# Second attention: the keys' low parts on GpSimd, and half of the in-band copies on ScalarE

### Which function is being tuned?

```python
scale = DIM_HEAD ** (-0.5)
q = hidden_states @ Wq
k, v = jnp.split(hidden_states @ Wkv, 2, axis=-1)
q, k, v = (_heads_to_batch(t, HEADS) for t in (q, k, v))
scores = jnp.einsum('bid,bjd->bij', q, k) * scale
probs = jax.nn.softmax(scores, axis=2)          # no causal mask here
out = jnp.einsum('bij,bjd->bid', probs, v)
return _batch_to_heads(out, HEADS) @ Wo + bo
```

### Which lines change?

The key pieces take the way of the query pieces: ScalarE copies each out of PSUM to the one SBUF buffer, and GpSimd subtracts the high part. Of the four in-band copies of a quad two stay on GpSimd; the other two go to ScalarE, one behind each of the exponentials of units 1 and 2 past the next quad's first. The readers wait on both counters.

```diff
     def low_on_pool(self, n):
-        return self.KEYS <= n < self.QK
+        return n < self.QK
...
-        band_kept = sem("band_kept")
+        band_kept, band_kept_act = sem("band_kept"), sem("band_kept_act")
...
# TensorE, ahead of the product with the values; VectorE, ahead of a quad's first transpose
-                        pe.wait_ge(band_kept, 4 * (m + 1))
+                        pe.wait_ge(band_kept, 2 * (m + 1))
+                        pe.wait_ge(band_kept_act, 2 * (m + 1))
...
-                    dve.wait_ge(band_kept, 4 * (before + 1))
+                    dve.wait_ge(band_kept, 2 * (before + 1))
+                    dve.wait_ge(band_kept_act, 2 * (before + 1))
...
# ScalarE
+            def keep_band(m, a):
+                act.wait_ge(turned_ready, QUAD * (m + 1))
+                if m >= plan.RING:
+                    act.wait_ge(values_done, (m - plan.RING) // L1_PER + 1)
+                nc.scalar.activation(in_place(m, a, a), as_turned(m, a, a), ACT.Copy).then_inc(band_kept_act, 1)
...
             for u in range(plan.END):
                 if u + 1 < U:
                     exponentials(u + 1)
+                if QUAD <= u < U + QUAD and u % QUAD < 2:
+                    keep_band(u // QUAD - 1, 2 + u % QUAD)
...
# GpSimd
-                for a in range(4):
+                for a in (0, 1):
                     nc.gpsimd.tensor_copy(in_place(m, a, a), as_turned(m, a, a)).then_inc(band_kept, 1)
-                pool.wait_ge(band_kept, 4 * (m + 1))
+                pool.wait_ge(band_kept, 2 * (m + 1))
```

### What does the profiler show before the change?

One profiled execution on the slowest core, in us unless ns is written; L12 is line 12 of the kernel. 1 busy time (PEld: TensorE's weight loads), 2 busy tenths in 40 slices (PEclk: granted clock), 3 DMA queues, 4 the chain that ended last, 5 costly groups with the idle time before them and its releaser, 6 DMA issues. The chain is left out here.

```text
span 1438.0 us, 20366 instructions
## 1 busy us (share of the span) xinstructions
PE 1281.2 (89%) x6408; PEld 776.6 (54%) x6408; DVE 1239.8 (86%) x2059; ACT 816.6 (57%) x1356; POOL 615.7 (43%) x733
## 2 busy tenths in 40 slices
PE   6999999987579999999999999999997589999998
PEld 3444444444444554554554545545543468888886
DVE  6878788843588999999999999999995779999998
ACT  2156666663455666665666666666552356666665
POOL 3312122111256776666776667676664001111110
PEclk9989999986689999999999999999998689999999
DMA  6701001000146676776677666667655067666662
GB/s 189 251 20 42 31 31 31 2 2 1 29 123 161 157 188 161 178 172 165 158 188 181 161 171 161 172 171 179 173 146 129 17 148 168 151 153 157 146 161 64
DMA packets 69802, 182.97 MB, mean 127 GB/s; under 512 B 17984, under 2 KB 27840, under 8 KB 65536
## 3 DMA queue, kind: packets, MB, share of 16 engines
q1 hardware_dynamic: 57264, 148.04, 40.9%
q0 software_dynamic: 12288, 33.57, 9.4%
q10 hardware_dynamic: 144, 0.07, 0.0%
HBM read 54.07 MB, written 9.96 MB: 45 GB/s over the span
## 5 line engine op out<-in xcount | busy, mean ns | idle before, releaser
L1054 ACT ACTIVATE a_probs<-a_scores,a_neg_max 128x1024 f32<-128x1024 f32 x256 | 285.4, 1115 | 187.8 <-DVE a_neg_max L954 185.1
L954 DVE TENSOR_REDUCE a_neg_max<-a_scores 128x1 f32<-128x1024 f32 x256 | 307.4, 1201 | 38.6 <-PE a_scores L880 37.6
L965 DVE STREAM_TRANSPOSE a_turned<-a_probs 128x1024 f32<-128x1024 f32 x256 | 314.9, 1230 | 2.7 <-ACT a_probs L1054 1.7
L1100 POOL COPY a_probsT<-a_turned 32x1024 f32<-32x1024 f32 x256 | 265.4, 1037 | 13.6
L893 PE MATMUL a_out_ps<-a_probsT,a_v 128*64 128x512 f32 x1024 | 244.4, 609 | 9.0 <-DMA a_probsT<-a_turned 8.8
L879 PE MATMUL a_scores<-a_k_hi,a_q 128*128 128x512 f32 x512 | 219.3, 428 | 22.2 <-ACT a_probs L1054 18.3
L579 ACT ACTIVATE a_probsT<-a_slots 128x1024 f32<-128x1024 f32 (+1 forms) x192 | 153.4, 811 | 113.6 <-PE a_slots L401 112.1
L880 PE MATMUL a_scores<-a_k_lo,a_q 128*128 128x512 f32 x512 | 204.3, 399 | 0.0
L1098 POOL DMA_DIRECT2D a_probsT<-a_turned x256 | 125.9, 498 | 133.7 <-issue 93.2
L1404 POOL TENSOR_TENSOR moe_w_lo<-moe_w,moe_w_hi 128x384 fp32r<-128x384 f32 x33 | 42.7, 1295 | 269.2 <-ACT moe_w_hi L1370 269.2
L879 PEld LDWEIGHTS a_scores<-a_k_hi,a_q 128*128 128x128 f32 x512 | 98.4, 192 | 91.0 <-issue 42.1
(11 more groups left out here) (194 smaller groups left out, 2283.2 us busy)
## 6 DMA issues: line engine op xcount, KB each, us to landing
a_probsT<-a_turned SPq DMA_DIRECT2D x512, 128.0 KB, 3.5
a_probsT<-a_turned POOLq DMA_DIRECT2D x256, 128.0 KB, 3.4
moe_comb<-comb_dram SPq DMA_DIRECT2D x64, 512.0 KB, 6.3
a_k_hi<-a_k_hi SPq DMA_DIRECT2D x64, 128.0 KB, 2.7
a_k_lo<-a_k_lo SPq DMA_DIRECT2D x64, 128.0 KB, 2.7
moe_w<-moe_w_dram SPq DMA_DIRECT2D x33, 192.0 KB, 4.8
a_q<-stacks_dram SPq DMA_DIRECT2D x32, 128.0 KB, 2.6
a_k<-stacks_dram SPq DMA_DIRECT2D x8, 512.0 KB, 4.3
```

The lines of the kernel that those rows point to most:

```text
L954: nc.vector.tensor_reduce(neg_max[:, i:i + 1], scores[:, u % plan.SLOTS, :], axis=AX.X, op=ALU.max, negate=True).then_inc(max_ready, 1)
L965: nc.vector.transpose(turned[:, m % plan.TURNED, :, :, t, :], probs[:, u % plan.PROBS, :].rearrange("p (k c i) -> p c k i", c=4, i=32)).th ...
L1054: nc.scalar.activation(probs[:, u % plan.PROBS, :], scores[:, u % plan.SLOTS, :], ACT.Exp, bias=neg_max[:, j:j + 1], accum_out=sums[:, n % ...
L1100: nc.gpsimd.tensor_copy(in_place(m, a, a), as_turned(m, a, a)).then_inc(band_kept, 1)
```

### How fast was the old version?

| what | value |
|---|---|
| median of three runs (lowest to highest) | 1430.49 us (1428.87 to 1434.59) |
| profiled execution, its span | 1439.78 us, 1438.0 us |
| busy over the span: PE, DVE, ACT, POOL | 89%, 86%, 57%, 43% |
| busy in 44.0 us of the second attention (644 to 688 us): PE, DVE, ACT, POOL | 40.51, 42.20, 27.94, 29.81 us |
| 420 to 990 us: DVE waits for scores of PE | 24.5 us in 27 waits |
| 420 to 990 us: ACT waits for PE in take_spread and take_values | 32.6 and 23.6 us, 13 waits each |
| exponential of one unit on ACT, with its sum read out | 1115 + 194 ns |

### Did it help?

Run time went up by 3.2%.

The changed kernel takes 1478.34 us (1476.55 to 1480.79, 4 runs) against 1429.68 us of the kernel before (1423.70 to 1434.59, 4 runs): ratio 1.032, 95% interval 1.0287 to 1.0353. It is slower by 48.7 us and lies above the forecast range, which ended at 1468 us.

A forecast was written before the change was run, and what follows sets the result against it. The prediction took VectorE to bound the second attention; 14 us of quad waits and 6 us in the first step made 20, less a few us of overlap with waits for TensorE: 1446 us, between 1420 and 1468.

The forecast's parts named there:

- the wait that carried the forecast: VectorE's transpose waiting for a quad's transfers, late behind SyncE's key copies: ends about 0.9 us later each step, 14 us.
- VectorE bounds the second attention: Second attention: VectorE, 42.2 us busy of a 44 us step, sets the time; the change takes 2.7 us a step off.
- turns into a wait that ends about 0.9 us later than before, in every step: 14 us: VectorE, at 683.4, waits for the quad, landing near 687.0 behind later key copies; loses 14 us in all.
- not about 1 us: Kernel before: quad in place near 685.1, VectorE's transpose needing it near 686.1, so only about 1 us was spare.
- the sum: 14 us from the quad wait and 6 us from the first step make 20, less a few us of overlap.
- no slack, and exponentials will come late: ScalarE goes from 28 to about 38 us a step, with 4.3 us of TensorE waits; exponentials late at units carrying a piece.
- The first step, forecast 6 us longer: First step: four pieces instead of two pass the one buffer at about 3.2 us each, some 6 us more.

### Why was the prediction wrong in size, though not in direction?

The prediction was 1446 us, slower by 16 us; the measured time is 1478.34 us against 1429.68 us. The direction came out as forecast, but mostly not by the wait that carried the forecast, and that much is luck.

The main cause: the change takes work off VectorE in a stretch of the step that TensorE paces, where it is worth nothing, and makes two other queues late for a place 10 us further on. ScalarE's two band copies run ahead of the copies that free a PSUM bank for TensorE (the side bank, through which the inverses of the sums, the projected values and the product with the output weights pass in turn). SyncE's key copies, now later, push back the transfers of the four units that TensorE multiplies with the values next, and the fetch of new weights. TensorE's clock then falls in most steps: the same matmuls took 550.7 instead of 527.1 us in 13 steps that lost 34.4 us. With both orders undone (the band copies at the end of their unit, the key copies behind the transfers) and the same work on each engine, the kernel took 1441.34 us instead of 1478.34 us, its mean step 44.09 instead of 46.42 us, and 12 of 13 steps kept the full clock.

- "VectorE bounds the second attention", from 42.2 us busy in a step of 44 us. This step failed. With 1.9 us a step less for VectorE and nothing moved elsewhere the kernel took 1432.85 us against 1429.58 us (ratio 0.9994 to 1.0047), and the step stayed at 43.7 us. In the first 14 us of the step TensorE has two projections, 32 matmuls with the values and the scores to do, with no gap over 0.2 us once it has begun on the values; in the steps compared it reaches the spreading of the inverses at 14.0 us in every kernel but one. VectorE is only about as fast there, so that time taken from it turns into waits. The Trainium skill, "Perfetto Trace Analysis", section "Identifying the Most-Contended Engine", takes occupancy as VectorE's measure and has the engine with the highest optimized first; by that rule 96% (41.92 of 43.71 us) would have made VectorE the target, and this measurement decides against it.
- The transfers of four units come late behind the key copies, and VectorE's saving "turns into a wait that ends about 0.9 us later than before, in every step: 14 us". The lateness is real; the size and the consumer were wrong. VectorE's wait for these transfers is 1.06 us, but it ends only 0.26 us later in the step than the same work started before (15.24 against 14.98 us): in the kernel before the last of them had landed 2.1 us ahead of that work, not about 1 us. The wait also ends inside the stretch that TensorE paces. With these transfers issued ahead of the key copies that wait vanished, and steps without new weights stayed at 45.60 us. What costs is the next four units, for which TensorE waits at its next product with the values: with the keys' subtractions on GpSimd and all band copies left there, that product starts 25.64 instead of 23.86 us into the step, and the kernel takes 1467.19 us against 1434.89 us. With the whole change that product is mostly late by ScalarE's delay already, and TensorE waits for the transfers in one step of 13, for 0.6 us. The late fetch of new weights, which the sum did not hold, is the part that shows there: every second step takes 47.53 instead of 45.47 us, and 46.16 us with the key copies moved behind those transfers.
- That ScalarE is left "no slack, and exponentials will come late" was said, but given no time in the sum. This term was put at nothing: with two of four band copies on ScalarE and the keys' subtractions left on VectorE the kernel takes 1469.79 us against 1434.89 us. Nor was it the exponentials: with both orders undone VectorE waits for them 36.3 us between 420 and 990 us, more than the 16.4 us in the changed kernel, and the step is back at 43.85 us. The band copies of 1.05 us stand ahead of two copies out of the side bank, and TensorE's wait there grows from 0.55 to 1.60 us. The Trainium skill, "PSUM — Partial Sum Buffer", section "Engine vs sequencer instructions", says that the queues of ScalarE, VectorE and GpSimd are strictly first in, first out; the trace agrees, each band copy ending 0.02 to 0.03 us before the copy that TensorE waits for. The product with the output weights then starts 2.0 us later, 1.0 us by this wait and the other 1.0 us while the clock falls, and VectorE waits for it.
- The clock was not in the prediction. With the transfers of the four units ahead of the key copies and the same wait of 1.6 us for the side bank in all 13 steps, those at the full clock took 44.41 and 44.83 us, those at 0.96 and 0.93 took 45.29 to 48.02 us. How much of the 48.7 us the clock costs by itself was not separated from what makes it fall.
- The two delays share one end and within a step don't add: undoing ScalarE's alone left the time at 1.033 of the kernel before, undoing SyncE's alone at 1.022, both at 1.008; the change as a whole is at 1.032. A sum of the two would have been wrong as well.
- The first step, forecast 6 us longer: VectorE's first maximum came 21.7 us after the last low part of the normalized input, against 17.6 us, so 4.1 us.
- The sum by what was measured: of the two profiled executions (spans of 1438.0 and 1474.8 us) the changed one is 34.4 us longer in 13 steps, 4.9 us from the last low part of the normalized input to the second step's first key piece, and 0.4 us behind the last step measured; the part ahead of the second attention was 3.0 us shorter. That makes 39.7 us for the second attention. The other 9 us of the 48.7 us between the medians were not traced to a place. The profiled execution of the kernel before was itself 10 us above its median, and its part ahead of the second attention took 381.2 us against 372.9 to 378.2 us in the other seven profiles, though no edit touches it.

### What carries over to other kernels?

An engine that is busy 96% of a step need not set its time: lay the same step of two kernels out from a common event and see which stretch changes length. Before work is moved to an engine with idle time, see what it will stand ahead of in that engine's queue, and who waits for that. When undoing one suspect leaves the time where it was, look in the trace whether its wait has gone and another has taken its end, and then undo both. Compare the busy time of the same matmuls in both kernels: a short new wait can be paid a second time, as a lower clock.

### What was not expected of the hardware?

TensorE's clock fell in most steps of the changed kernel. It had waited 0.38 us for exponentials and 1.60 us for the side bank; the stretches of 3 us around and after that (their length, busy time of PE, PEld, DVE, ACT and POOL with the number of instructions, granted clock, DMA share, GB/s):

```profile
655.00:658.00 3.00, 1.88 (x9) 1.09 (x8) 1.94 (x3) 2.98 (x6) 2.55 (x2) 1.00 0.83 195
658.00:661.00 3.00, 1.97 (x13) 1.97 (x14) 3.00 (x5) 2.93 (x5) 2.83 (x5) 0.87 0.90 227
661.00:664.00 3.00, 3.00 (x13) 2.60 (x13) 1.90 (x2) 2.60 (x5) 1.20 (x2) 0.56 0.92 276
664.00:667.00 3.00, 3.00 (x14) 1.89 (x14) 2.92 (x4) 1.06 (x2) 0.00 (x0) 1.00 0.21 60
```

That is 1.2 GHz at the end of the second row and for most of the third, 2.4 GHz before and after. In the kernel before, with waits of 0.38 and 0.55 us at the same place, it stayed at 2.4 GHz. The Trainium skill, "TensorE: Matmul & The Clock Gate", section "HAM oscillation — how this bites in real kernels", tells of a kernel whose waits between groups of matmuls put the clock back to half each time. The trace agrees that the clock falls behind a wait in 11 of 13 steps, but the waits there are longer than the 1.60 us here, and two steps with waits of 1.60 us kept the full clock; the measurement decides. What made these two differ is not shown. Nor is every wait followed by a fall: with the keys' subtractions on GpSimd and all band copies left there, TensorE waited 0.84 and 1.02 us in a step at the full clock, and 12 of 13 steps kept it.
